# First phase: z of the next batch transposed into the upper half of bank C in slot 5, and the row maxima into a corner of bank B

## The chip, the cores and the metric

The kernel runs on one NeuronCore of a Trainium2 chip. The metric is device time in microseconds of one execution, as the median of several runs. The core's engines run their own instruction streams and meet through semaphores: TensorE (PE; its weight loads are shown apart as PEld), VectorE (DVE), ScalarE (ACT), GpSimd (POOL) and SyncE (SP, which issues most of the transfers). PSUM, the memory that PE writes into, has eight banks of 128 x 512 fp32 words.

## The reference

Three blocks with residuals run over 32 batches of 256 tokens of 128 channels: an attention with 16 heads of 8 channels and rotary embedding followed by a gated feed-forward (the first phase), a windowed attention with a small memory network whose weights take one gradient step (the second), and the same feed-forward again (the third). The first phase is the one that the change touches:

```python
x = x + _L0_attn_a_ref(_layernorm(x), ...)       # inside: z = _ln(x); q, k, v = z @ weights
#   q, k rotated and normalised per head; scores = einsum('bhqd,bhkd->bhqk', qn, kn) / sqrt(8)
#   attn = softmax(scores); a = einsum('bhqk,bhkd->bhqd', attn, v); return a @ out_w + out_b
x = x + _L0_ffn_ref(_layernorm(x), W_r, W_k, W_v, mu_r, mu_k)
```

## The kernel before

The first phase is a software pipeline written out by hand (`phase_a`). Round c is cut into eight slots p = 0 to 7, one for each pair of heads, and each engine has a `body(c)` that says in which slot it issues what. In one round PE works on several batches at once: projections, rotation and normalisation of batch c, scores for the row maxima of batch c-2 (`scores`, L304, into the bank pair psS), shifted scores for the exponentials of batch c-4 (`shifted`, L321, into psE), attention times values (`pv`, L335, into psV), and output projection and feed-forward of batches c-5 and c-6.

In every slot PE first issues `scores(c-2, p)` and `shifted(c-4, p)`. `scores` waits until DVE has finished the row maximum of the slot before (`row_max`, L793), because there is one pair of banks for them. `row_max` in turn waits for the scores. Between the row maxima DVE has other work: the variances and the Newton steps of `rsqrt` in slots 3 to 5, the product `normed` (L858) in slot 6.

Three single banks are shared by the small steps: psA (`proj_q`, `centre`, `ffn_kr`, `ffn_v`), psB (`var` and the small DVE steps of the inverse roots; `hr_t`, L415, fills the whole bank and `normed` reads it) and psC (`out_t`, `fz_t`, `on_t`, `out_proj`, `proj_v`). No two engines may touch a bank at the same time, and the waits in the code are written by bank.

The steps which the change touches, with their lines in the kernel before:

- `z_t(c+1)` on PE, L365: two transposes of the normalised input Z of the next batch, from batch 3 on into the lower half of psA, at the end of slot 4. ACT copies the result to ZT1 (`z_t`, L614) in its slot 4. The readers of ZT1 are `proj_v(c+1)` in slot 7 (L392) and `proj_q` in the next slot 0 (L377, L378).
- `on_t(c-5)` on PE, L435: two transposes of the attention output into the lower half of psC, in slot 5. It waits for ON from DVE, for the copy ZT of batch c+1, and for the four copies of `fz_t(c-6)` out of psC on ACT (L667 and L668, in ACT's slots 3 and 4). ACT copies the result to ONT in its slot 5 (L659), after `spread` (L643, into HX, which `hr_t` transposes in slot 6).
- `ffn_kr(c-6)` on PE, L467 and L470, follows `on_t` in slot 5. It reads FX, which POOL adds up (`mix`, L1055) from the copies of `fz_t`.
- `max_t(c-3)` on PE, L349: one transpose of the collected row maxima into psC, in slot 0 behind `pv(c-5, 3)`. ACT negates and copies it (`max_parts`, L606).

Of the kernel before, what the change touches and what calls it, by code (L numbers as in the profile page):

```python
# [13 lines left out]
ACT = mybir.ActivationFunctionType  # L14
# [5 lines left out]
P = 128  # L20
T = 256
# [44 lines left out]
def phase_a(nc, dram, B, held):  # L66
# [80 lines left out]
    def on(b):  # L147

        return 0 <= b < B
# [130 lines left out]
    def tensor(pe):  # L280
# [62 lines left out]

        def max_t(b):
            wait(pe, "max", b, per=NP)
            wait(pe, "v", b + 3)
            if b >= B - 3:
                wait(pe, "x1", b - 3)
            nc.tensor.transpose(psC[0:32, 0:P], MX[:, b % 2, :], ident[:]).then_inc(S["mxT_ps"], 1)  # L349

        def zt_bank(b):

            return psC if b < 3 else psA

        def z_t(b):
            wait(pe, "z", b)
            if b == 1:
                pe.wait_ge(S["obias"], 1)
            if b == 2:
                wait(pe, "v", b - 1)  # L360
            if b >= 3:
                wait(pe, "square", b - 1)
                wait(pe, "centred", b - 1)
            for t in range(NT):
                mm = nc.tensor.transpose(zt_bank(b)[:, t * P:(t + 1) * P], Z[:, t, :], ident[:])  # L365
            mm.then_inc(S["zT_ps"], 1)
# [13 lines left out]
        def proj_v(b):  # L380
            wait(pe, "zT", b)
            if b == 0:
                pe.wait_ge(S["wall"], 3)
            wait(pe, "x1", b - 6)
            if b < 3:
                wait(pe, "zT", b)
            if b == 3:
                wait(pe, "v", b - 1)
            if 4 <= b < 6:
                wait(pe, "mT", b - 4)  # L390
            for t in range(NT):
                mm = nc.tensor.matmul(psC[:, t * (P + 1):(t + 1) * (P + 1)], ZT1[:, t * P:(t + 1) * P], wall[:, 2 * P:3 * P + 1], start=True, stop=True)  # L392
            mm.then_inc(S["vp_ps"], 1)
# [8 lines left out]
        def var(b):  # L402
            wait(pe, "square", b)
            wait(pe, "normed", b - 1)
            for t in range(NT):
                for k in range(2):
                    mm = nc.tensor.matmul(psB[:, (2 * t + k) * 16:(2 * t + k + 1) * 16], SQ[:, k * T + t * P:k * T + (t + 1) * P], heads_w[:], start=True, stop=True)
            mm.then_inc(S["var_ps"], 1)
# [8 lines left out]

        def out_t(b):
            wait(pe, "ot", b, per=2)
            wait(pe, "mT", b + 2)  # L420
            if b >= B - 2:
                wait(pe, "x1", b - 1)
            for t in range(NT):
                for half in range(2):
                    at = (2 * t + half) * P
                    mm = nc.tensor.transpose(psC[:, at:at + P], OT[:, half, t * P:(t + 1) * P], ident[:])
            mm.then_inc(S["otT_ps"], 1)

        def on_t(b):
            wait(pe, "on", b)  # L430
            wait(pe, "zT", b + 6)
            if b < B - 1:
                wait(pe, "fzT", b - 1, per=4)
            for t in range(NT):
                mm = nc.tensor.transpose(psC[:, t * P:(t + 1) * P], ON[:, t, :], ident[:])  # L435
            mm.then_inc(S["onT_ps"], 1)

        def out_proj(b):
            wait(pe, "onT", b)
            wait(pe, "onT", b)  # L440
            for t in range(NT):
                mm = nc.tensor.matmul(psC[:, t * P:(t + 1) * P], ONT[:, t * P:(t + 1) * P], ow[:], start=True, stop=True)
            mm.then_inc(S["outp_ps"], 1)
# [14 lines left out]
        def ffn_kr(b):  # L458
            if b == 0:
                pe.wait_ge(S["prep"], 3)  # L460
            wait(pe, "square", b + 6)
            wait(pe, "centred", b + 6)
            wait(pe, "zT", b + 7)
            if b >= B - 6:
                wait(pe, "gv", b - 1)
            wait(pe, "mixed", b, per=2, done=1)
            nc.tensor.matmul(psA[:, 0:T], wk_t[:], FX[:, 1, :], start=True, stop=True)  # L467
            wait(pe, "mixed", b, per=2)
            for t in range(NT):
                mm = nc.tensor.matmul(psA[:, T + t * P:T + (t + 1) * P], FX[:, 0, t * P:(t + 1) * P], wr_t[:], start=True, stop=True)  # L470
            mm.then_inc(S["kr_ps"], 1)
# [8 lines left out]
        def body(c):  # L480
            for p in range(NP):
# [5 lines left out]
                if p == 0:  # L487
                    if on(c):
                        proj_q(c)
                    if on(c - 5):  # L490
                        pv(c - 5, 3)
                    if on(c - 3):
                        max_t(c - 3)
                if p == 1:
                    if on(c):
                        centre(c)
# [10 lines left out]
                if p == 4:  # L507
                    if on(c - 4):
                        pv(c - 4, 1)
                    if on(c + 1):  # L510
                        z_t(c + 1)
                if p == 5:
                    if on(c - 5):
                        on_t(c - 5)
                    if on(c - 6):
                        ffn_kr(c - 6)
                if p == 6:
# [63 lines left out]
    def scalar(act):  # L581
# [21 lines left out]
        def max_parts(b):  # L603
            wait(act, "mxT_ps", b)
            wait(act, "ml", b - 1)
            nc.scalar.activation(MT[:], psC[0:32, 0:P], ACT.Copy, scale=-1.0).then_inc(S["mT"], 1)  # L606
            wait_dma(act, max_out, b - 1, dmas=2)
            wait(act, "mT", b)
            nc.scalar.activation(MP[:, 0, :], MT[:], ACT.Copy).then_inc(S["mh"], 1)

        def z_t(b):
            wait(act, "zT_ps", b)
            wait(act, "q_ps", b - 1)
            nc.scalar.activation(ZT1[:], (psC if b < 3 else psA)[:, 0:T], ACT.Copy).then_inc(S["zT"], 1)  # L614

        def proj_v(b):
            wait(act, "vp_ps", b)
# [37 lines left out]

        def on_t(b):
            wait(act, "onT_ps", b)
            wait(act, "outp_ps", b - 1)
            nc.scalar.activation(ONT[:], psC[:, 0:T], ACT.Copy).then_inc(S["onT"], 1)  # L659

# [16 lines left out]
        def body(c):  # L677
            for p in range(NP):
# [14 lines left out]
                if p == 4:  # L693
                    if 0 <= c - 6 < B - 4:
                        fz_t(c - 6, 0)
                    if on(c + 1):
                        z_t(c + 1)
                    if on(c - 4):
                        ot(c - 4, 0)
                if p == 5:  # L700
                    if on(c):
                        spread(c)
                    if on(c - 5):
                        on_t(c - 5)
                if p == 6:
                    if on(c - 6):
                        ffn_kr(c - 6)
# [467 lines left out]
def phase_b(nc, dram, B, held, fixed, A):  # L1175
# [122 lines left out]
    def tensor(pe):  # L1298
# [3 lines left out]
        pe.wait_ge(S["wts"], 1)  # L1302
        pe.wait_ge(S["folds"], 2)
        pe.wait_ge(A["normed"], B)
        nc.tensor.matmul(psM[:], fold[:], w1_t[:], start=True, stop=False)
        nc.tensor.matmul(psM[:], corner[:], b1row[:], start=False, stop=True).then_inc(S["folded_ps"], 1)
        yield -7
# [957 lines left out]
```

## Time and profile before

| what | value |
|---|---|
| median of 3 runs | 1386.79 us |
| profiled execution | 1383.6 us, span 1381.8 us |
| PE busy | 1302.5 us (94% of the span) |
| DVE busy | 1125.4 us (81%) |
| ACT busy | 904.5 us (65%) |
| POOL busy | 503.6 us (36%) |
| first phase | about the first 640 us |

Busy time of PE overlaps: matmuls are pipelined and their ends are modelled, so a start says more than an end. The rows that the argument needs stand in a section of their own below.

### The profile page before, as it was taken

How to read it: one execution, taken by the hardware profiler on the slowest of the kernel's cores; microseconds unless marked ns; L12 is line 12 of the kernel's file. 1: busy time of each engine (PE TensorE's matmuls, PEld its weight loads, DVE VectorE, ACT ScalarE, POOL GpSimd, SP SyncE). 2: the span in 40 equal slices, each digit the busy share in tenths (PEclk: the TensorE clock that was granted, in tenths of full speed). 3: DMA queues.
4: the chain of work that ended last, by engine and by line, in shares of the span. 5: the costliest groups of instructions: out<-in, count | busy, mean ns of one | idle time of the engine just before them, and what ended most of it. 6: DMA issues, size and time to landing. Idle time of an engine off the chain costs nothing.

```text
span 1381.8 us, 33016 instructions
## 1 busy us (share of the span) xinstructions
PE 1302.5 (94%) x10579; PEld 859.7 (62%) x10579; DVE 1125.4 (81%) x2849; ACT 904.5 (65%) x2504; POOL 503.6 (36%) x815
## 2 busy tenths in 40 slices
PE   6889999999999999987899999999999998999996
PEld 5445555555555555544566666666666665888885
DVE  5888988888999988875788888888888875787876
ACT  3268888888888888875456556655665653656563
POOL 5536666666666666532111111111111100233232
PEclk9999999999999999999999999999999999999998
DMA  3323322222233322210100110010000001223230
GB/s 79 78 74 80 83 77 75 68 80 80 80 90 102 102 74 79 64 42 16 32 24 28 32 49 26 26 32 24 28 28 29 20 17 42 77 81 89 81 87 29
DMA packets 101964, 79.62 MB, mean 58 GB/s; under 512 B 13780, under 2 KB 95124, under 8 KB 101796
## 3 DMA queue, kind: packets, MB, share of 16 engines
q1 hardware_dynamic: 100820, 76.99, 20.2%
q8 instruction: 88, 1.44, 0.5%
q10 hardware_dynamic: 976, 0.54, 0.2%
q14 instruction: 80, 0.66, 0.2%
HBM read 49.70 MB, written 27.79 MB: 56 GB/s over the span
## 4 chain that ended last, share of the span: by engine, by line
PE 49%; DVE 1%; issue 1%; ACT 0%; POOL 0%; DMA 0%; POOLq 0%; SPq 0%; DVEq 0%; ACTq 0%
PE b_g L1383 4%; PE b_psZ L1399 4%; PE b_psD L1320 4%; PE b_g L1370 4%; PE b_psZ L1331 4%; PE d_psO L1939 4%; PE d_psH L1931 4%; PE b_psM L1432 2%; PE b_psR L1376 2%; PE b_psL L1361 2%; PE b_psR L1392 2%; PE b_psD L1422 2%; PE b_psM L1444 1%; PE b_psM L1452 1%; PE d_psG L1957 1%
## 5 line engine op out<-in xcount | busy, mean ns | idle before, releaser
L793 DVE TENSOR_REDUCE a_MX<-a_psS 128x4 f32<-128x1024 f32 x248 | 302.7, 1220 | 40.2 <-PE a_psS L304 40.2
L596 ACT ACTIVATE a_PT<-a_psE 128x512 f32<-128x512 f32 x504 | 274.2, 603 | 56.8 <-PE a_psE L321 56.4
L1796 POOL TENSOR_TENSOR b_SWB<-b_b2col,b_SW 128x128 f32<-128x128 f32 x65 | 39.5, 608 | 367.3 <-ACT b_SW L1515 367.3
L335 PE MATMUL a_psV<-a_PT,a_VX 128*32 128x256 f32 x2048 | 138.8, 389 | 0.5 <-ACT a_PT L596 0.5
L1534 ACT ACTIVATE b_TH<-b_psZ 128x512 f32<-128x512 f32 x65 | 38.8, 597 | 128.8 <-PE b_psZ L1331 124.4
L304 PE MATMUL a_psS<-a_KS,a_QS 48*128 48x256 f16 x992 | 97.9, 275 | 20.4 <-DVE a_MX L793 15.9
L321 PE MATMUL a_psE<-a_QS,a_KS 50*128 50x256 bf16 x1008 | 98.0, 271 | 5.6 <-ACT a_PT L596 5.6
L1554 ACT ACTIVATE b_PR<-b_psL,b_mx 128x128 f32<-128x128 f32 x260 | 92.9, 368 | 6.4 <-DVE b_mx L1689 5.5
L335 PEld LDWEIGHTS a_psV<-a_PT,a_VX 128*32 128x32 f32 x2048 | 53.8, 110 | 52.4 <-issue 29.8
L304 PEld LDWEIGHTS a_psS<-a_KS,a_QS 48*128 48x128 bf16 x992 | 29.2, 94 | 89.5 <-DVE a_MX L793 57.1
L1682 DVE SCALAR_TENSOR_TENSOR b_HH<-b_TH,b_psZ 128x512 f32<-128x512 f32 x65 | 44.7, 687 | 43.5 <-ACT b_TH L1534 43.5
L1399 PEld LDWEIGHTS b_psZ<-b_HT,b_w_t 128*128 128x128 f32 x520 | 65.5, 191 | 18.3 <-ACT b_HT L1546 16.2
L1383 PE MATMUL b_g<-b_HH,b_ER 128*128 128x512 f32 x130 | 69.8, 618 | 0.6 <-DVE a_GV L885 0.6
L1399 PE MATMUL b_psZ<-b_HT,b_w_t 128*128 128x128 f32 x520 | 69.1, 276 | 0.9 <-ACT b_HT L1546 0.9
L1320 PE MATMUL b_psD<-b_w,b_ET 128*128 128x512 f32 x130 | 66.9, 596 | 2.0 <-DVE b_ET L1722 1.0
L1370 PE MATMUL b_g<-b_DZ,b_Z 128*128 128x512 f32 x130 | 66.9, 596 | 0.8 <-DVE b_DZ L1665 0.7
L1665 DVE SCALAR_TENSOR_TENSOR b_DZ<-b_U,b_psD 128x512 f32<-128x512 f32 x65 | 44.7, 687 | 26.3 <-PE b_psD L1320 25.3
L1331 PE MATMUL b_psZ<-b_w1f,b_XT 128*128 128x512 f32 x128 | 65.4, 592 | 0.0
L2131 POOL TENSOR_TENSOR d_rs<-d_rs,d_mhalf 128x2 f32<-128x2 f32 x32 | 22.3, 697 | 110.0 <-DVE d_rs L2075 110.0
L1931 PE MATMUL d_psH<-d_ZT,b_W1N 128*128 128x256 f32 x256 | 60.6, 380 | 0.5 <-issue 0.5
L1939 PE MATMUL d_psO<-d_HT,b_W2TN 128*128 128x256 f32 x256 | 60.6, 380 | 0.0
L2033 ACT ACTIVATE d_HT<-d_psH,b_B1N 128x256 f32<-128x256 f32 x128 | 53.6, 470 | 8.3 <-PE d_psH L1931 7.5
(300 smaller groups left out, 3392.5 us busy)
## 6 DMA issues: line engine op xcount, KB each, us to landing
a_KS<-kparts SPq DMA_DIRECT2D x63, 192.0 KB
a_QS<-qparts SPq DMA_DIRECT2D x126, 96.0 KB
qparts<-a_QP SPq DMA_DIRECT2D x64, 96.0 KB, 2.2
a_X<-x_in SPq DMA_DIRECT2D x32, 128.0 KB, 2.4
kparts<-a_KP SPq DMA_DIRECT2D x64, 64.0 KB, 2.1
x<-a_X SPq DMA_DIRECT2D x32, 128.0 KB, 1.8
b_X<-x SPq DMA_DIRECT2D x32, 128.0 KB, 2.9
zT<-b_XT SPq DMA_DIRECT2D x32, 128.0 KB, 1.7
```

The source lines that it names most:

```text
L304: mm = nc.tensor.matmul(score_banks(b, p)[:, s, t, :], QS[rows, b % UK, p, t * P:(t + 1) * P], KS[rows, b % UK, p, :], start=True, stop=True)
L321: mm = nc.tensor.matmul(shifted_bank(b, p, s)[:, kt, :], KS[rows, b % UK, p, kt * P:(kt + 1) * P], QS[rows, b % UK, p, :], start=True, sto ...
L335: mm = nc.tensor.matmul(psV[32 * h:32 * h + 32, 0:T], VX[:, b % UV, kt, at:at + 32], PT[:, gg, kt, h, :], start=(gg == 0 and kt == 0), sto ...
L596: nc.scalar.activation(PT[:, g % 2, :, h + s, :], shifted_bank(b, p, s), ACT.Exp).then_inc(S["exp"], 1)
L793: nc.vector.reduce_max(MX[:, b % 2, :].rearrange("q (s n) -> q s n", s=2)[:, :, 2 * p:2 * p + 2], score_banks(b, p)[:], AX.X).then_inc(S[" ...
L1320: nc.tensor.matmul(psD[:], ET[:, i % 2, :], w2[:], start=True, stop=True).then_inc(S["dh_ps"], 1)
L1331: nc.tensor.matmul(psZ[:], XT[:, b % UN, t * P:(t + 1) * P], w1f[:], start=True, stop=True).then_inc(S["z1_ps"], 1)
L1370: nc.tensor.matmul(g1[:], Z[:, b % UN, t, :], DZ[:, t, :], start=(i == 0), stop=(i == TILES - 1), skip_group_check=True).then_inc(S["dw1_p ...
L1383: nc.tensor.matmul(g2[:], ER[:, i % 2, :], HH[:, i % 2, :], start=(i == 0), stop=(i == TILES - 1), skip_group_check=True)\
L1399: mm = nc.tensor.matmul(psPred, w2_t[:, n, :], HT[:, n, :], start=(n == 0), stop=(n == NC - 1), skip_group_check=True)
L1931: nc.tensor.matmul(psH[n // 2][:, n % 2, :], w1n[:, n * P:(n + 1) * P], ZT[:, b % 3, :], start=True, stop=True).then_inc(S["h_ps"], 1)
L1939: mm = nc.tensor.matmul(psO[:, 0:T], w2tn[:, n, :], HT[:, b % 2, n, :], start=(n == 0), stop=(n == NC - 1))
```

## The change

Three things change, all in the first phase.

1. `z_t` for batches from 3 on goes to the upper half of psC (columns 256 to 511) instead of the lower half of psA. On PE it moves from the end of slot 4 to slot 5, between `on_t` and `ffn_kr`. On ACT its copy moves from slot 4 to slot 5, behind the copy of `on_t`, and `spread` now follows these two.
2. `max_t` goes to columns 256 to 383 of psB, on 32 partitions, instead of psC, and is issued ahead of `pv(c-5, 3)`.
3. The waits follow the banks. `on_t` and `ffn_kr` no longer wait for ZT, nor `out_t` for the copy of the maxima; `out_proj` waits for ZT of batch c+1, `var` for the copy of the maxima, and the copy of ON on ACT for the transposes of z. One wait is added at the first use of a bank by the second phase.

The diff, cut to its core (hunk positions left out):

```diff
         def max_t(b):
             wait(pe, "max", b, per=NP)
-            wait(pe, "v", b + 3)
-            if b >= B - 3:
-                wait(pe, "x1", b - 3)
-            nc.tensor.transpose(psC[0:32, 0:P], MX[:, b % 2, :], ident[:]).then_inc(S["mxT_ps"], 1)
+            wait(pe, "normed", b + 2)
+            nc.tensor.transpose(psB[0:32, T:T + P], MX[:, b % 2, :], ident[:]).then_inc(S["mxT_ps"], 1)
         def zt_bank(b):
-            return psC if b < 3 else psA
+            return psC[:, 0:T] if b < 3 else psC[:, T:2 * T]
         def z_t(b):
             wait(pe, "z", b)
...
             if b >= 3:
-                wait(pe, "square", b - 1)
-                wait(pe, "centred", b - 1)
+                wait(pe, "on", b - 6)
+                wait(pe, "v", b - 1)
...
         def proj_v(b):
...
-            if 4 <= b < 6:
-                wait(pe, "mT", b - 4)
         def var(b):
             wait(pe, "square", b)
             wait(pe, "normed", b - 1)
+            wait(pe, "mT", b - 3)
         def out_t(b):
             wait(pe, "ot", b, per=2)
-            wait(pe, "mT", b + 2)
         def on_t(b):
             wait(pe, "on", b)
-            wait(pe, "zT", b + 6)
             if b < B - 1:
                 wait(pe, "fzT", b - 1, per=4)
         def out_proj(b):
             wait(pe, "onT", b)
-            wait(pe, "onT", b)
+            if b < B - 6:
+                wait(pe, "zT", b + 6)
         def ffn_kr(b):
...
             wait(pe, "square", b + 6)
             wait(pe, "centred", b + 6)
-            wait(pe, "zT", b + 7)
         def body(c):                       # PE
                 if p == 0:
                     if on(c):
                         proj_q(c)
+                    if on(c - 3):
+                        max_t(c - 3)
                     if on(c - 5):
                         pv(c - 5, 3)
-                    if on(c - 3):
-                        max_t(c - 3)
                 if p == 4:
                     if on(c - 4):
                         pv(c - 4, 1)
-                    if on(c + 1):
-                        z_t(c + 1)
                 if p == 5:
                     if on(c - 5):
                         on_t(c - 5)
+                    if on(c + 1):
+                        z_t(c + 1)
                     if on(c - 6):
                         ffn_kr(c - 6)
         def max_parts(b):                  # ACT
-            nc.scalar.activation(MT[:], psC[0:32, 0:P], ACT.Copy, scale=-1.0).then_inc(S["mT"], 1)
+            nc.scalar.activation(MT[:], psB[0:32, T:T + P], ACT.Copy, scale=-1.0).then_inc(S["mT"], 1)
         def z_t(b):
-            nc.scalar.activation(ZT1[:], (psC if b < 3 else psA)[:, 0:T], ACT.Copy).then_inc(S["zT"], 1)
+            nc.scalar.activation(ZT1[:], psC[:, 0:T] if b < 3 else psC[:, T:2 * T], ACT.Copy).then_inc(S["zT"], 1)
         def on_t(b):
             wait(act, "onT_ps", b)
+            if b < B - 6:
+                wait(act, "zT_ps", b + 6)
         def body(c):                       # ACT
                 if p == 4:
                     if 0 <= c - 6 < B - 4:
                         fz_t(c - 6, 0)
-                    if on(c + 1):
-                        z_t(c + 1)
                     if on(c - 4):
                         ot(c - 4, 0)
                 if p == 5:
+                    if on(c - 5):
+                        on_t(c - 5)
+                    if on(c + 1):
+                        z_t(c + 1)
                     if on(c):
                         spread(c)
-                    if on(c - 5):
-                        on_t(c - 5)
         pe.wait_ge(A["normed"], B)         # second phase, first use of psM
+        pe.wait_ge(A["mT"], B)
```

How the instructions stand, in a round of the steady part. On PE, the end of slot 4 and slot 5 in the kernel before (a row that ends in x2 or more is as many instructions; a fp32 matmul shows twice as often in the trace):

```order
L335 MATMUL a_psV<-a_PT,a_VX 32x256 x8
L365 MATMUL a_psA<-a_ident,a_Z 128x128 x2
L304 MATMUL a_psS<-a_KS,a_QS 128x256 x4
L321 MATMUL a_psE<-a_QS,a_KS 128x256 x4
L435 MATMUL a_psC<-a_ident,a_ON 128x128 x2
L467 MATMUL a_psA<-a_FX,a_wk_t 128x256
L470 MATMUL a_psA<-a_wr_t,a_FX 128x128 x2
```

The same place with the change, with its own line numbers (L363 is `z_t`, L430 `on_t`, L462 and L465 `ffn_kr`):

```order
L335 MATMUL a_psV<-a_PT,a_VX 32x256 x8
L304 MATMUL a_psS<-a_KS,a_QS 128x256 x4
L321 MATMUL a_psE<-a_QS,a_KS 128x256 x4
L430 MATMUL a_psC<-a_ident,a_ON 128x128 x2
L363 MATMUL a_psC<-a_ident,a_Z 128x128 x2
L462 MATMUL a_psA<-a_FX,a_wk_t 128x256
L465 MATMUL a_psA<-a_wr_t,a_FX 128x128 x2
```

The two transposes of z went from ahead of the scores of slot 5 to behind the transposes of ON. In the order of issue that is later than before.

On ACT, slots 4 and 5 in the kernel before, from the last `fz_t` copies to the exponentials of slot 6 (L596 are the exponentials, L601 the copy of the attention output):

```order
L667 ACTIVATE a_FC<-a_psC,a_vecs 128x256
L668 ACTIVATE a_FP<-a_psC,a_past 128x255
L614 ACTIVATE a_ZT<-a_psA 128x256
L601 ACTIVATE a_OT<-a_psV 128x256
L596 ACTIVATE a_PT<-a_psE 128x2x256 x2
L643 ACTIVATE a_HX<-a_hr 128x512
L659 ACTIVATE a_ONT<-a_psC 128x256
L596 ACTIVATE a_PT<-a_psE 128x2x256 x2
```

The same place with the change (L656 is the copy of ON, L609 that of z, L638 `spread`):

```order
L664 ACTIVATE a_FC<-a_psC,a_vecs 128x256
L665 ACTIVATE a_FP<-a_psC,a_past 128x255
L596 ACTIVATE a_OT<-a_psV 128x256
L591 ACTIVATE a_PT<-a_psE 128x2x256 x2
L656 ACTIVATE a_ONT<-a_psC 128x256
L609 ACTIVATE a_ZT<-a_psC 128x256
L638 ACTIVATE a_HX<-a_hr 128x512
L591 ACTIVATE a_PT<-a_psE 128x2x256 x2
```

The copy of z went behind the exponentials of slot 5, the copy of ON ahead of `spread`.

## Rows read from the trace of the kernel before

**Rows 1.** PE's waits, 100 to 575 us: total us, times, longest.

```profile
PE a_psS L304 <- DVE a_MX L793: 8.3, 29, 0.8
PE a_psC L435 <- ACT a_ZT L614: 7.8, 25, 0.5
```

**Rows 2.** Timeline of PE, one round: start us, us, instruction, idle before and releaser.

```profile
317.26 0.44 PE L365 MATMUL a_psA<-a_ident,a_Z 128*128 128x128 f32 x2
317.77 0.39 PE L304 MATMUL a_psS<-a_KS,a_QS 48*128 48x256 f16 x4
...
318.68 0.41 PE L435 MATMUL a_psC<-a_ident,a_ON 128*128 128x128 f32 x2 [0.30 <-ACT a_ZT L614]
318.93 0.66 PE L467 MATMUL a_psA<-a_FX,a_wk_t 128*128 128x256 f32 x2
319.42 0.61 PE L470 MATMUL a_psA<-a_wr_t,a_FX 128*128 128x128 f32 x4
319.96 0.39 PE L304 MATMUL a_psS<-a_KS,a_QS 48*128 48x256 f16 x4
...
320.51 1.07 PE L335 MATMUL a_psV<-a_PT,a_VX 128*32 128x256 f32 x16
321.51 0.66 PE L415 MATMUL a_psB<-a_ident,a_HX 128*128 128x128 f32 x4
```

**Rows 3.** Timeline of DVE, same round, its row maxima of slots 4 to 6.

```profile
316.50 1.21 DVE L793 TENSOR_REDUCE a_MX<-a_psS 128x4 f32<-128x1024 f32 x1
...
318.30 1.22 DVE L793 TENSOR_REDUCE a_MX<-a_psS 128x4 f32<-128x1024 f32 x1
...
320.49 1.22 DVE L793 TENSOR_REDUCE a_MX<-a_psS 128x4 f32<-128x1024 f32 x1 [0.57 <-PE a_psS L304]
```

**Rows 4.** Timeline of ACT, same round.

```profile
317.81 0.50 ACT L668 ACTIVATE a_FP<-a_psC,a_past 128x255 f32<-128x255 f32 x1
318.16 0.42 ACT L614 ACTIVATE a_ZT<-a_psA 128x256 f32<-128x256 f32 x1
...
318.69 1.14 ACT L596 ACTIVATE a_PT<-a_psE 128x512 f32<-128x512 f32 x2
319.95 0.63 ACT L643 ACTIVATE a_HX<-a_hr 128x512 f32<-128x512 f32 x1
320.49 0.36 ACT L659 ACTIVATE a_ONT<-a_psC 128x256 f32<-128x256 f32 x1
```

**Rows 5.** Timeline of POOL, same round.

```profile
316.29 0.61 POOL L1034 TENSOR_TENSOR a_Z<-a_Z,a_s 128x256 f32<-128x256 f32 x1
...
318.39 0.72 POOL L1055 TENSOR_TENSOR a_FX<-a_FC,a_FP 128x256 f32<-128x256 f32 x1 [0.80 <-ACT a_FP L668]
```

**Rows 6.** Timeline of PE and ACT in a late round that has no z_t.

```profile
605.34 0.39 PE L304 MATMUL a_psS<-a_KS,a_QS 48*128 48x256 f16 x4 [0.18 <-DVE a_MX L793]
...
605.58 0.49 ACT L668 ACTIVATE a_FP<-a_psC,a_past 128x255 f32<-128x255 f32 x1
...
606.21 0.41 PE L435 MATMUL a_psC<-a_ident,a_ON 128*128 128x128 f32 x2 [0.26 <-ACT a_FP L668]
```

**Rows 7.** Timeline of PE in an early round, z_t with no wait behind it.

```profile
44.63 0.38 PE L365 MATMUL a_psA<-a_ident,a_Z 128*128 128x128 f32 x2
44.94 0.39 PE L304 MATMUL a_psE<-a_KS,a_QS 48*128 48x256 f16 x4
```

**Rows 8.** Timeline of PE and ACT in slot 0: the transpose of the maxima.

```profile
308.87 0.28 PE L349 MATMUL a_psC<-a_ident,a_MX 128*32 128x128 f32 x1
...
309.19 0.27 ACT L606 ACTIVATE a_MT<-a_psC 32x128 f32<-32x128 f32 x1 [0.19 <-PE a_psC L349]
```

**Rows 9.** Stretches: start:end, length; PE, PEld, DVE, ACT, POOL busy (x instructions); PEclk, DMA share, GB/s.

```profile
62.00:64.00 2.00, 0.55 (x2) 0.15 (x2) 1.97 (x5) 0.31 (x1) 0.00 (x0) 1.00 0.20 54
82.00:84.00 2.00, 2.00 (x20) 0.93 (x24) 1.45 (x2) 1.63 (x4) 0.00 (x0) 0.50 0.00 0
...
100.00:200.00 100.00, 94.88 (x966) 56.13 (x966) 89.55 (x207) 84.30 (x202) 61.60 (x99) 1.00 0.27 72
```

**Rows 10.** Timeline of PE, one attention-times-values step at the lower clock.

```profile
82.88 1.93 PE L335 MATMUL a_psV<-a_PT,a_VX 128*32 128x256 f32 x16
```

## Prediction

> **What bounds the kernel now.** The change lies in the first phase, so I looked only at that. I began with the waits of PE over the steady part, 100 to 575 us [rows 1]. Two waits make up almost all of them: 8.3 us on the row maxima of DVE, and 7.8 us in 25 times on the copy of z by ACT, ahead of `on_t`. The second is the one that the change takes away. The most that its removal alone can give is therefore 7.8 us, 0.6% of the time. Next I took one round apart on the timelines, because a wait is worth its length only where nothing else is late behind it.
>
> On PE [rows 2] slot 5 begins with the scores at 317.77. On DVE the row maximum of slot 4 runs from 316.50 for 1.21 us, to 317.71 [rows 3]. So these scores are held by DVE, and start 0.06 after it. The z transposes just ahead of them (317.26) fill time in which PE would wait anyway. From 317.77 on PE itself is the late one: the scores of slot 6 start at 319.96, while DVE had finished the row maximum of slot 5 at 318.30 + 1.22 = 319.52 and then sat idle 0.57 us for PE before the next one [rows 3]. The reader is to see this change of hands: up to 317.77 DVE sets the pace, from there to `hr_t` (321.51) PE does, and what slot 5 of PE becomes longer or shorter by enters the round whole.
>
> **The change part by part.** *The wait of `on_t` on the copy of z.* The trace shows 0.30 us of idle PE, with the copy ending at 318.16 + 0.42 = 318.58 and `on_t` starting at 318.68 [rows 2, 4]. When it goes, `on_t` still waits for the last copy of `fz_t` out of the same bank, and that ends at 317.81 + 0.50 = 318.31 [rows 4]. This is late next. The late rounds, which have no z_t, show it alone: the copy ends at 605.58 + 0.49 = 606.07, `on_t` starts at 606.21, 0.14 later [rows 6]. With the same handover `on_t` starts at 318.31 + 0.14 = 318.45, so the removal gives 0.23 us a round, not 0.30.
>
> *The z transposes in slot 5.* They leave a place where they cost nothing, since the scores of slot 5 stay at 317.77 for DVE, and they enter the part where PE is late. Their cost is a distance from start to start: two transposes of the same shape take 318.93 - 318.68 = 0.25 us from `on_t` to `ffn_kr` [rows 2], and z_t itself takes 44.94 - 44.63 = 0.31 where nothing is waited for behind it [rows 7]. I take the middle, 0.28. Their input is there: POOL ends Z at 316.29 + 0.61 = 316.90 [rows 5]. ON is ready for `on_t` and so for them, and the values of batch c were copied out of the bank in slot 0.
>
> *Slot 5 as a whole.* `ffn_kr` then starts at 318.45 + 0.25 + 0.28 = 318.98 instead of 318.93: 0.05 us later a round. Its second half, L470, also needs FX, which POOL ends at 318.39 + 0.72 = 319.11 [rows 5], and it starts at 319.42 anyway, so that is covered by 0.3 us. Even if all the idle time went and z_t cost its least, a round would gain 0.30 - 0.25 = 0.05; if `on_t` did not move at all, it would lose 0.31.
>
> *ACT's slots 4 and 5.* The same copies in another order. Between 318.16 and 318.69 ACT starts two copies, that of z and another [rows 4], so without the first the exponentials of slot 5 start about half of these 0.53 sooner, at 318.42, and end at 318.42 + 1.14 = 319.56. The copies of ON and z come next. Both wait for z's transposes, which are done at 318.45 + 0.25 + 0.44 = 319.14, so ACT is not held: 0.4 us to spare. The copies take 0.36 and 0.42, which brings `spread` to 320.34 at the latest instead of 319.95, and its end, 0.63 on, to 320.97; `hr_t` needs it at 321.51 [rows 2, 4]. That is the cover, 0.54 us. It costs nothing as long as it holds; if it were used up, each further 0.1 us would add 0.1 to a round. The readers of the copy of z stand behind `hr_t`, over 1 us after it.
>
> *The maxima in slot 0.* One transpose of 0.28 us changes places with a `pv` step; the scores behind the two start when both are done, as before. ACT's 0.19 us of idle time ahead of its copy goes [rows 8], but the exponentials that follow wait for PE's next shifted scores. Nothing. The waits that were added on `var`, `out_proj` and ACT's copy of ON are for work that ended before; those that were taken off `out_t` and `ffn_kr` do not show among PE's waits [rows 1]. The one wait in the second phase comes once, and costs some tenths of a us at most.
>
> *Sum.* 25 rounds [rows 1] of +0.05 us make +1.2 us. The ends: 25 x -0.05 = -1.2 and 25 x +0.31 = +7.8. The sum is made against the profiled execution of 1383.6 us (span 1381.8), which is 3.2 us under the median of 1386.79, so it reads 1384.8 there and **1388.0 us** for the median.
>
> **The rivals.** (a) *Little or no change*, as summed: 1388. (b) *Faster*: PE's own handovers are late in slot 4, not the row maximum, so that the scores of slot 5 start up to 0.30 us sooner without z_t ahead of them, and the `fz_t` copy moves with them. For it speaks that the distance from z_t to these scores, 0.51, is longer than the unhindered 0.31 by 0.20 only [rows 2, 7]. Against it: the row maximum ends 0.06 ahead of them, the late round without z_t waits there for DVE all the same, 0.18 us [rows 6], and the `fz_t` copy has no reason to move. It would give 25 x 0.30 = 7.5 us less, 1379.3. (c) *Slower*: `on_t` does not come sooner, and z_t stands behind it unhidden. This is so from the point at which the last `fz_t` copy ends 0.23 us later than it does now, or at which ACT's copy of ON is held for z's transposes 0.4 + 0.54 + 0.3 us longer than reckoned above, so that `hr_t` waits for HX. The price is 25 x 0.31 = 7.8: 1394.6. The Trainium skill, "Perfetto Trace Analysis", section Matmuls, speaks for this one: independent matmul groups should go round through different PSUM banks, so that one is copied out while the next is written, and here two groups that had two banks now share one. By that rule the sum is 1394.6, by the rows above, where the copy would not start sooner anyway, 1388.0. (d) *The clock.* PE's granted clock was 0.50 at 82 to 84 us, the lower level of 1.2 GHz, and it had begun to fall just after the stretch of 62 to 64 us in which PE was busy 0.55 of 2 us [rows 9]. A `pv` step takes 1.93 us there instead of 1.07 [rows 2, 10]. The change leaves a new gap of 0.4 us on PE in slot 4 of each round. If that brought the lower clock into the steady part, the four `pv` steps of a round alone would cost 4 x 0.86 = 3.4 us, and 25 rounds 86: 1473. Against it: the clock stayed at 1.00 from 100 to 200 us with 5% of the time idle [rows 9], and the gap only moves there from slot 5. The Trainium skill, "TensorE: Matmul & The Clock Gate", section What's actually happening, states that the slow clock is the default and activity lifts it; the trace agrees in that the idle PE lost it. In the early rounds the moved transposes may shift such a stretch by 1 or 2 us either way. (e) *It doesn't do what it says.* In words it is a slot sooner, in the issue order z_t comes later. Since nobody reads the copy before slot 7, that changes no time.
>
> **How the numbers follow.** (a) with (e) 0.75, (b) 0.10, (c) 0.13, (d) 0.02. About 2%, 28 us, is what a measurement here can tell from no change, and (a), (b) and (c) lie within it. Slower by over 2%: 0.03, for (d) and for a stall of ACT of over 1 us a round. Faster by over 2%: 0.01, since no row holds 28 us that the change could free. Within: 0.96. The range takes in the ends of (b) and (c): 1379 to 1396.
>
> **What would show it.** In the profile after, the wait of `on_t` on ACT's copy of z is gone and one on `a_FP` (the copy of `fz_t`) of about 0.1 us stands there; the scores of slot 5 now show an idle time of about 0.4 us on the row maxima; `ffn_kr` starts 1.2 us after these scores, as before; ONT and ZT stand together ahead of HX; DVE's idle 0.57 us in slot 6 stays. The prediction is wrong if the distance from one round to the next changes by more than 0.3 us, if `hr_t` waits for HX, or if the clock falls after 100 us.

## The result and the profile after

| kernel | median, runs | ratio to before, 95% interval | profiled execution, span |
|---|---|---|---|
| before | 1386.76 us, 6 | – | 1383.6 us, 1381.8 us |
| changed | 1380.89 us, 6 (1380.38 to 1383.91) | 0.9959 [0.9945, 0.9973] | 1380.87 us, 1379.1 us |

The change makes the kernel 5.9 us faster, 0.4%. One of the six runs of the kernel before took 2120.62 us and is left out of the ratio. The time lies inside the range and within the 2%, but on the other side of no change from the +1.2 us forecast. The two profiled executions stand only 2.7 us apart, so part of the 5.9 is not in these two traces. The experiments come back to it.

**Where the profiled time went.** I cut both executions at the same instructions: the second matmul of `proj_q` in round 6 and in round 31 of the first phase, and then the third phase's first pass. Up to round 6 there are 106.43 us before and 106.27 after; from round 6 to round 31, 456.89 and 453.49; behind that 818.48 and 819.34. So the gain in the traces is 3.40 us in 25 rounds of the steady part; the 0.86 that is lost again behind lies in the stretch up to the third phase (600.8 and 601.6), which also differs by over 1 us among the experiments. The median distance from one round to the next is 18.24 us before and 18.12 after. The rest of the 3.40, some 0.4, is single rounds that were longer than the median: they add 0.9 us in the kernel before and 0.6 in the changed one.

**Slot 5, where z's transposes now stand.** PE's waits of the changed kernel over 100 to 575 us (total us, times, longest), to be held against [rows 1]:

```profile
PE a_psS L304 <- DVE a_MX L790: 19.0, 53, 0.6
PE a_psA L395 <- DVE a_YS L820: 5.2, 26, 0.5
PE a_psC L430 <- ACT a_FP L665: 0.5, 2, 0.3
```

The wait of `on_t` on the copy of z, 7.8 us, is gone, and in its place only 0.5 us on the copy of `fz_t` are listed. The wait on the row maxima grew from 8.3 to 19.0 us: the time that z's transposes used to fill in slot 4 is idle now. The second line, 0.4 us and one wait in the kernel before, belongs to slot 0, below. One round of PE, slots 5 and 6, against [rows 2]:

```profile
334.10 0.39 PE L304 MATMUL a_psS<-a_KS,a_QS 48*128 48x256 f16 x4 [0.44 <-DVE a_MX L790]
...
334.81 0.41 PE L430 MATMUL a_psC<-a_ident,a_ON 128*128 128x128 f32 x2
335.06 0.38 PE L363 MATMUL a_psC<-a_ident,a_Z 128*128 128x128 f32 x2
335.27 0.60 PE L462 MATMUL a_psA<-a_FX,a_wk_t 128*128 128x256 f32 x2
335.71 0.61 PE L465 MATMUL a_psA<-a_wr_t,a_FX 128*128 128x128 f32 x4
336.25 0.39 PE L304 MATMUL a_psS<-a_KS,a_QS 48*128 48x256 f16 x4
```

The scores of slot 5 still start for DVE, after 0.44 us of idle time, as the forecast had it. `on_t` starts 0.71 us after them; before it was 318.68 - 317.77 = 0.91. That is 0.20 in this round, 0.21 in the median of the rounds, against 0.23 reckoned. What follows is cheaper than reckoned. z_t takes 335.27 - 335.06 = 0.21 from start to start, and `ffn_kr` itself has become shorter: 0.44 from its first line (L462) to its second (L465), where it took 319.42 - 318.93 = 0.49 before. From these scores to those of slot 6 it is 2.15 us now and 319.96 - 317.77 = 2.19 then. The weight loads of the same stretch show what goes with it:

```profile
334.78 0.20 PEld L430 LDWEIGHTS a_psC<-a_ident,a_ON 128*128 128x128 f32 x2 [0.35 <-issue]
334.95 0.25 PEld L363 LDWEIGHTS a_psC<-a_ident,a_Z 128*128 128x128 f32 x2
335.17 0.30 PEld L462 LDWEIGHTS a_psA<-a_FX,a_wk_t 128*128 128x128 f32 x2
335.52 0.60 PEld L465 LDWEIGHTS a_psA<-a_wr_t,a_FX 128*128 128x128 f32 x4
```

The load of `ffn_kr` starts at 335.17, 0.10 us ahead of its matmul, beside z's transposes. In the kernel before, in the round of [rows 2], the same load starts only 0.04 ahead of its matmul at 318.93:

```profile
318.89 0.30 PEld L467 LDWEIGHTS a_psA<-a_FX,a_wk_t 128*128 128x128 f32 x2
```

The second half of `ffn_kr` (L465) loads FX as its weights, which POOL adds up:

```profile
334.74 0.73 POOL L1052 TENSOR_TENSOR a_FX<-a_FC,a_FP 128x256 f32<-128x256 f32 x1 [0.53 <-ACT a_FP L665]
```

FX ends at 334.74 + 0.73 = 335.47, and the load starts 0.05 us later. In the kernel before it started 0.10 after FX (319.21 and 319.11). So FX is now the next late thing in slot 5; e3 below shows what that means.

DVE in the same round, its row maxima of slots 4 to 6, against [rows 3]: the last one still waits for PE, 0.43 us instead of 0.57. DVE had time to spare there, so what PE gains in slot 5 passes through.

```profile
332.83 1.21 DVE L790 TENSOR_REDUCE a_MX<-a_psS 128x4 f32<-128x1024 f32 x1
...
334.74 1.22 DVE L790 TENSOR_REDUCE a_MX<-a_psS 128x4 f32<-128x1024 f32 x1
...
336.78 1.22 DVE L790 TENSOR_REDUCE a_MX<-a_psS 128x4 f32<-128x1024 f32 x1 [0.43 <-PE a_psS L304]
```

ACT, against [rows 4]: the copies of ON and of z stand in a row ahead of HX, which ends at 336.39 + 0.63 = 337.02, in time for `hr_t` at 337.79. ACT's new order costs nothing.

```profile
334.16 0.50 ACT L665 ACTIVATE a_FP<-a_psC,a_past 128x255 f32<-128x255 f32 x1
...
335.74 0.45 ACT L656 ACTIVATE a_ONT<-a_psC 128x256 f32<-128x256 f32 x1
336.00 0.46 ACT L609 ACTIVATE a_ZT<-a_psC 128x256 f32<-128x256 f32 x1
336.39 0.63 ACT L638 ACTIVATE a_HX<-a_hr 128x512 f32<-128x512 f32 x1
```

**Slot 0, which the forecast put at nothing.** PE in slot 0 of the kernel before: the second half of `proj_q`, then `pv`, the transpose of the maxima, and the scores of slot 1; further down the first half of `centre` in slot 1 and the scores of slot 3.

```profile
325.58 0.59 PE L378 MATMUL a_psA<-a_ZT,a_wall 128*128 128x256 f32 x2
326.11 1.07 PE L335 MATMUL a_psV<-a_PT,a_VX 128*32 128x256 f32 x16
327.11 0.28 PE L349 MATMUL a_psC<-a_ident,a_MX 128*32 128x128 f32 x1
327.32 0.39 PE L304 MATMUL a_psS<-a_KS,a_QS 48*128 48x256 f16 x4
...
328.02 1.10 PE L399 MATMUL a_psA<-a_YC,a_centre_w 128*128 128x512 f32 x2
...
332.10 0.39 PE L304 MATMUL a_psS<-a_KS,a_QS 48*128 48x256 f16 x4
```

And of the changed kernel:

```profile
323.75 0.59 PE L376 MATMUL a_psA<-a_ZT,a_wall 128*128 128x256 f32 x2
324.18 0.27 PE L347 MATMUL a_psB<-a_ident,a_MX 128*32 128x128 f32 x1
324.39 1.07 PE L335 MATMUL a_psV<-a_PT,a_VX 128*32 128x256 f32 x16
325.39 0.39 PE L304 MATMUL a_psS<-a_KS,a_QS 48*128 48x256 f16 x4
...
326.19 1.10 PE L395 MATMUL a_psA<-a_YC,a_centre_w 128*128 128x512 f32 x2 [0.19 <-DVE a_YS L820]
...
330.21 0.39 PE L304 MATMUL a_psS<-a_KS,a_QS 48*128 48x256 f16 x4
```

The same three steps take 1.74 us before (0.53 + 1.00 + 0.21) and 1.64 after (0.43 + 0.21 + 1.00). A `pv` step directly behind the projection starts 0.53 after it, although the exponentials that it reads had ended 1.8 us earlier on ACT, at 324.27; the short transpose starts 0.43 after it, and `pv` then costs the 0.21 from the transpose that the scores had cost. So the order is worth 0.10 us on PE. Only part of it goes through, for DVE is busy there with YS. Before:

```profile
327.01 0.86 DVE L823 SCALAR_TENSOR_TENSOR a_YS<-a_psA,a_bcol,a_sinT 128x256 f32<-128x256 f32 x2
327.85 1.23 DVE L793 TENSOR_REDUCE a_MX<-a_psS 128x4 f32<-128x1024 f32 x1
```

After:

```profile
325.18 0.87 DVE L820 SCALAR_TENSOR_TENSOR a_YS<-a_psA,a_bcol,a_sinT 128x256 f32<-128x256 f32 x2
325.96 1.22 DVE L790 TENSOR_REDUCE a_MX<-a_psS 128x4 f32<-128x1024 f32 x1
```

Before, the row maximum started 0.84 after YS, 0.53 after the scores: PE was late. After, it starts 0.78 behind YS and only 0.57 after the scores: 0.06 came through. On PE itself nothing is left of the 0.10, because `centre` waits for YS. It starts 2.44 us after the second half of the projection in both kernels (328.02 - 325.58 and 326.19 - 323.75); the 0.10 is idle time ahead of it now, which makes this wait long enough for the list above. The 0.06 goes by way of DVE, whose row maxima all come that much sooner. PE gets it back at the scores of slot 3, 6.46 us after that second half instead of 6.52 (330.21 - 323.75 and 332.10 - 325.58).

### The profile page after: what moved, and what is told of

Its sections match the earlier page's. It is cut to its first block, busy times and chain, and to the rows that moved or that the text cites. A ratio compares the mean times of both kernels' runs of the same rounds, so it can differ in the third digit from the quotient of the medians.

```text
span 1379.1 us, 32953 instructions
## 1 busy us (share of the span) xinstructions
PE 1294.0 (94%) x10579; PEld 860.4 (62%) x10579; DVE 1124.2 (82%) x2849; ACT 903.4 (66%) x2504; POOL 504.5 (37%) x815
## 4 chain that ended last, share of the span: by engine, by line
PE 49%; DVE 1%; issue 1%; ACT 0%; POOL 0%; DMA 0%; POOLq 0%; SPq 0%; DVEq 0%; ACTq 0%
PE b_g L1381 4%; PE b_psZ L1397 4%; PE b_psD L1318 4%; PE b_g L1368 4%; PE b_psZ L1329 4%; PE d_psO L1937 4%; PE d_psH L1929 4%; PE b_psM L1430 2%; PE b_psR L1374 2%; PE b_psL L1359 2%; PE b_psR L1390 2%; PE b_psD L1420 2%; PE b_psM L1442 1%; PE b_psM L1450 1%; PE d_psG L1955 1%
```

## The experiments

Three theories stood against each other. A: in slot 0 the order of transpose and `pv` is worth 0.06 us a round, in slot 5 the change is worth another 0.05 to 0.08. B: only one of the two places counts. C: the steady rounds are not the cause, and the granted clock in the early rounds makes the difference. (In the expectations below, "theory A" and "rival" mean what each of them says there.) The table holds all runs: the distance of rounds is the median over rounds 7 to 30, and "6 to 31" the whole way from round 6 to round 31, both from the profiled execution. How far such a way is repeated is seen in two pairs: before and e7 have the same steady rounds and differ by 0.32 us, the changed kernel's two executions (e9) by 0.23.

| kernel | round distance | 6 to 31, against before | median us (runs) | ratio to before, 95% |
|---|---|---|---|---|
| before | 18.24 | – | 1386.76 (6) | – |
| changed | 18.12 | -3.40 | 1380.89 (6) | 0.9959 [0.9945, 0.9973] |
| e1_max_only | 18.19 | -1.66 | 1383.63 (11) | 0.9985 [0.9975, 0.9995] |
| e2_z_only | 18.17 | -2.02 | 1381.61 (8) | 0.9975 [0.9963, 0.9987] |
| e3_free_on | 18.17 | -1.84 | 1383.41 (12) | 0.9981 [0.9967, 0.9995] |
| e4_max_free_on | 18.11 | -3.54 | 1382.71 (8) | 0.9970 [0.9956, 0.9983] |
| e5_bank_only | 18.25 | -0.14 | 1382.70 (1) | single run |
| e6_order_only | 18.53 | +6.98 | 1395.16 (1) | single run |
| e7_before_fill | 18.25 | +0.32 | 1385.23 (12) | 0.9996 [0.9983, 1.0008] |
| e8_after_fill | 18.11 | -3.50 | 1378.73 (6) | 0.9950 [0.9935, 0.9966] |
| e9_after_again | 18.11 | -3.63 | 1380.46 (10) | 0.9967 [0.9953, 0.9980] |
| e10_double_z | 18.33 | +1.83 | 1383.51 (1) | single run |

### The two halves apart

**e1_max_only**: the kernel before with the maxima's part alone.

```diff
-            wait(pe, "v", b + 3)
...
-            nc.tensor.transpose(psC[0:32, 0:P], MX[:, b % 2, :], ident[:])...
+            wait(pe, "normed", b + 2)
+            nc.tensor.transpose(psB[0:32, T:T + P], MX[:, b % 2, :], ident[:])...
...
+                    if on(c - 3):
+                        max_t(c - 3)
                     if on(c - 5):
                         pv(c - 5, 3)
-                    if on(c - 3):
-                        max_t(c - 3)
```

> Only the second part: the maxima's transpose in bank B, ahead of pv in slot 0; z as before. Theory A (read from the trace after): on PE the way from proj_q to the scores of slot 1 becomes 0.10 us shorter, of which DVE's sine copies let 0.06 through, so the rounds come every 18.17 us instead of 18.23, about 1.6 us in all. Rival R (the gain is a stretch of lower clock in the early rounds, which this or that order shifts): distance stays at 18.23, the time moves by 0 or by about 3 us.

**e2_z_only**: the changed kernel with the lines of e1 put back as they were before, so that z's part stands alone.

> Only the first part: z into the upper half of bank C in slot 5, the maxima as before. Theory A: from the scores of slot 5 to those of slot 6 2.15 us instead of 2.20, so 18.18 us from round to round, about 1.4 us in all. My prediction on record would say 0.05 us longer, 18.28. Rival R: 18.23, and 0 or about 3 us in all.

Measured: -1.66 us for the maxima and -2.02 for z from round 6 to 31, together -3.68 against -3.40 for the whole change. Both halves count, and they add up within the 0.3 us above, so B falls. PE's waits agree: the kernel with the maxima alone has the new 5.2 us on YS and the old 8.2 us on the copy of z; the one with z alone has 0.4 us on YS, as before, and none on the copy of z.

### Slot 0: bank or order

**e5_bank_only**: e1 with the two steps back in their old order, the new bank kept.

```diff
-                    if on(c - 3):
-                        max_t(c - 3)
                     if on(c - 5):
                         pv(c - 5, 3)
+                    if on(c - 3):
+                        max_t(c - 3)
```

> The kernel before with the maxima's transpose in bank B, but still behind pv. Theory A (the order gives the 0.10 on PE, since pv starts 0.53 us after proj_q's second matmul and the short transpose only 0.43): distance of rounds unchanged, 18.23 us. Rival B (the bank gives it, because ACT's copy is freed): 18.18, as in e1.

**e6_order_only**: the kernel before with the transpose ahead of `pv`, still into bank psC.

> The kernel before with the maxima's transpose ahead of pv, but still in bank C, where it has to wait for the copy of the values on ACT. Theory A: that copy ends about 0.35 us after PE is free, so the transpose, pv and the scores of slot 1 come 0.25 us later than before: distance 18.4 to 18.5 us. Rival B (the order alone is enough and the copy is in time): 18.18.

Measured: the bank alone gives nothing (18.25; in slot 0 again 0.53, 1.00). The order alone costs 0.30 us a round, 7.0 us from round 6 to 31, and its one time is 9.7 us above the median of before beside it (1385.45), a little more than expected. Its slot 0 on PE:

```profile
333.06 0.59 PE L378 MATMUL a_psA<-a_ZT,a_wall 128*128 128x256 f32 x2
333.89 0.27 PE L349 MATMUL a_psC<-a_ident,a_MX 128*32 128x128 f32 x1 [0.24 <-ACT a_VX L627]
334.10 1.07 PE L335 MATMUL a_psV<-a_PT,a_VX 128*32 128x256 f32 x16
335.10 0.39 PE L304 MATMUL a_psS<-a_KS,a_QS 48*128 48x256 f16 x4
```

In psC the transpose has to wait for ACT's copy of the values, and starts 0.83 after the projection instead of 0.43. `pv` waits behind it. So the two edits of slot 0 need each other: the order brings the gain, and the other bank is what allows it.

### Slot 5: is it the removed wait or the moved transposes

**e3_free_on**: the kernel before, where `on_t` no longer waits for the copy of z (it lies in another bank). z stays hidden in slot 4, which by the forecast's own terms should give 0.23 without the price of 0.28.

```diff
         def on_t(b):
             wait(pe, "on", b)
-            wait(pe, "zT", b + 6)
```

> The kernel before with one wait less: on_t no longer waits for the copy of z, z stays in bank A at the end of slot 4; ffn_kr still waits for that copy. Theory A: z's transposes stay hidden in DVE's time, on_t starts 0.23 us sooner at the end of the fz_t copy, ffn_kr about 0.24 sooner at the end of the copy of z; L470 is then held by FX, so 0.15 to 0.24 a round: 18.00 to 18.08, 4 to 6 us in all, more than the change's own slot 5. Rival B (z's transposes behind on_t are a filler that hides the start of ffn_kr after a stall): the gain stays under that of e2, 0.05 a round.

Measured: 18.17, a gain of 0.07 us a round. The expected 0.15 to 0.24 was missed, and so was rival B, for e2 gains no more than e3. The stretch around slot 5 on PE, its weight loads, ACT and POOL shows what took the rest:

```profile
340.25 0.39 PE L304 MATMUL a_psS<-a_KS,a_QS 48*128 48x256 f16 x4
...
340.65 0.42 ACT L613 ACTIVATE a_ZT<-a_psA 128x256 f32<-128x256 f32 x1
...
340.88 0.73 POOL L1054 TENSOR_TENSOR a_FX<-a_FC,a_FP 128x256 f32<-128x256 f32 x1 [0.51 <-ACT a_FP L667]
...
340.94 0.41 PE L434 MATMUL a_psC<-a_ident,a_ON 128*128 128x128 f32 x2
...
341.30 0.30 PEld L466 LDWEIGHTS a_psA<-a_FX,a_wk_t 128*128 128x128 f32 x2 [0.18 <-issue]
341.33 0.67 PE L466 MATMUL a_psA<-a_FX,a_wk_t 128*128 128x256 f32 x2
...
341.66 0.60 PEld L469 LDWEIGHTS a_psA<-a_wr_t,a_FX 128*128 128x128 f32 x4
...
341.84 0.61 PE L469 MATMUL a_psA<-a_wr_t,a_FX 128*128 128x128 f32 x4
```

`on_t` starts at 0.69 after the scores, nearly as in the changed kernel. But `ffn_kr` writes psA, where z still lies, and its first load starts only at 341.30, 0.23 after the copy of z ends (340.65 + 0.42 = 341.07). So one step down the line the same copy is waited for again, and from `on_t` to `ffn_kr` it takes 0.39 instead of 0.25.

That holds the first half. The second half is held by FX. POOL ends it at 340.88 + 0.73 = 341.61; the load that reads it starts 0.05 later, its matmul 0.23 later. The trace gives this 0.05 as the median of rounds 7 to 30, here and in the changed kernel, while it is 0.10 in the kernel before. There the second half started 319.42 - 319.11 = 0.31 after FX. So with `on_t` free, slot 5 could gain 0.31 - 0.23 = 0.08 us and no more as long as FX comes when it does, whether `ffn_kr` waits for z or not.

That is the other half of why the moved transposes are cheap: from `on_t` to the second half of `ffn_kr` it is 0.90 us here, without z_t in between, and 0.90 in the changed kernel, with it. There the transposes fill time in which the second half would have had to wait for FX. I read this hold from the two traces, and did not vary FX by itself.

**e4_max_free_on**: e1 and e3 together.

> e1 and e3 together: z in bank A in slot 4, on_t free of its copy, the maxima in bank B ahead of pv. Theory A: the two gains add, 17.94 to 18.02 us from round to round, 5.5 to 7.5 us under the kernel before and under the changed kernel too by 2 to 4. Rival B: not better than the changed kernel, 18.12.

Measured: 18.11, and -3.54 from round 6 to 31, as much as the whole change and as rival B had it. The hope that it would beat the change was not met: 0.9970 [0.9956, 0.9983] beside 0.9959 [0.9945, 0.9973]. z in slot 4 and z in slot 5 are worth the same, as they must be where FX sets the end of the slot.

**e10_double_z**: the changed kernel, where PE transposes z twice into the same place from batch 7 on. It prices the pair in slot 5.

```diff
-            for t in range(NT):
+            for t in list(range(NT)) * (2 if b >= 7 else 1):
```

> The changed kernel with z's two transposes issued twice in slot 5, from batch 7 on. It measures what one more such pair costs between on_t and ffn_kr. Theory A (a pair costs its start-to-start distance once the weight loads run ahead): 0.21 to 0.22 a round, 18.32 to 18.34 us. My prediction on record would say 0.28: 18.39. If PE had spare time there: 18.12.

```profile
334.92 0.41 PE L430 MATMUL a_psC<-a_ident,a_ON 128*128 128x128 f32 x2
335.17 0.60 PE L363 MATMUL a_psC<-a_ident,a_Z 128*128 128x128 f32 x4
335.60 0.60 PE L462 MATMUL a_psA<-a_FX,a_wk_t 128*128 128x256 f32 x2
336.04 0.61 PE L465 MATMUL a_psA<-a_wr_t,a_FX 128*128 128x128 f32 x4
```

Measured, as expected: four transposes take 0.43, so a pair is worth 0.22, and the round grew from 18.12 to 18.33, by 0.21. What is added to PE's work in slot 5 enters the round whole, as the forecast said: the load of L465 starts 0.24 us after FX here, so FX holds it no more. The price of an added pair is 0.21 and not the 0.28 that I took. The reverse doesn't hold. In the kernel before `on_t` to the second half of `ffn_kr` took 0.74, 0.16 less than the 0.90 of the changed kernel; but with the earlier `on_t` it takes 0.90 without the pair too (e3), so taking the pair out of slot 5 again would gain next to nothing.

### The other part of the 5.9 us: the early rounds

**e9_after_again**: the changed kernel as it is, again.

> The changed kernel once more, beside runs of the kernel before on the same chip, to split the measured 5.9 us. Theory A: rounds 6 to 31 are 3.4 us shorter in the profile, as in the first profile of it, and runs of the two kernels with the same mean granted clock are 3 to 4 us apart; what the medians differ by beyond that goes with the clock. Rival R: runs at the same clock are 5 us or more apart, so that the change saves something outside these rounds too.

Measured: 1380.46 against 1384.69 for the kernel before beside it, 0.9967. The distance 18.11 came out again, while its round 6 began at 110.11 us instead of 106.27. Two stretches of the changed kernel's first execution (start:end, length; busy time of PE, PEld, DVE, ACT, POOL with instructions; granted clock; DMA share; GB/s):

```profile
64.00:68.00 4.00, 2.18 (x10) 1.31 (x10) 3.23 (x6) 0.80 (x2) 0.00 (x0) 0.74 0.01 2
72.00:76.00 4.00, 2.99 (x24) 1.38 (x28) 3.44 (x12) 2.02 (x5) 1.43 (x2) 1.00 0.58 155
```

The same stretches of this second one:

```profile
64.00:68.00 4.00, 2.06 (x12) 1.12 (x13) 3.90 (x8) 1.01 (x2) 0.00 (x0) 1.00 0.08 22
72.00:76.00 4.00, 3.34 (x14) 1.74 (x13) 2.86 (x6) 2.22 (x6) 1.64 (x4) 0.50 0.41 89
```

One and the same kernel has the low clock in other places from one execution to the next. Over all kernels the start of round 6 lies between 103.86 and 111.50 us, and it goes with the mean granted clock of the execution: 0.992 for the two earliest starts (103.86 and 104.19), 0.983 for the latest. The times of all runs show the same. In a fit over 136 timed runs with their clocks, with a level for each kernel and one slope, 0.001 more of mean clock goes with 0.94 us less, and 0.9 us of scatter remain. At the same mean clock of 0.989 the levels are 1384.5 us for before (60 runs), 1380.9 and 1380.4 for the changed kernel's two sets, 1382.4 for e1, 1382.3 for e2, 1382.1 for e3, 1380.6 for e4; those of the altered kernels are uncertain by 0.3 to 0.4. The change is worth 3.6 to 4.1 us there, its halves 2.1 and 2.2. Within that uncertainty these are the sums of the rounds, found a second way, and rival R's 5 us or more did not come. The rest of the 5.9, about 2 us, goes with the clock: the median run of before had 0.987, that of the changed kernel 0.989. This last step is argued and not shown, since the clocks of before in the first comparison are not on record and those of its 60 later runs stand in for them.

**e7_before_fill** and **e8_after_fill**: both kernels with extra matmuls on PE in the early rounds, into a bank that is not read at that time, to keep the clock up.

```diff
-                    keep_busy({2: 1, 3: 1}.get(c, 0), psV[:, 0:T])
+                    keep_busy({2: 1, 3: 1}.get(c, 0) + {(2, 5): 4, (3, 5): 4, (3, 1): 1, (4, 0): 1, (4, 1): 2}.get((c, p), 0), psV[:, 0:T])
...
-            keep_busy(1)
+            keep_busy(6)
```

> The kernel before with dummy matmuls into an idle bank in the early rounds (6 instead of 1 at the end of the opening, 4 more in slot 5 of rounds 2 and 3, one in slot 1 of round 3, 3 in slots 0 and 1 of round 4), where PE waits. Theory A (the spread of 7 us between runs of one kernel is the lower clock in stretches of these rounds): the stretches at the lower clock before 90 us go or become fewer, the runs come closer together, near the best of the kernel before, 1382. Rival C (the spread has another source): the spread stays, the time rises by what the dummies cost, up to 3 us.

> The changed kernel with the same dummy matmuls. Theory A (the change itself is worth 0.12 us a round, 3.1 us in all, and what was measured beyond it is the clock in the early rounds): 3.1 us, 2.5 to 3.7, under e7, near 1379. Rival R (the change is worth the whole 5.7 us by what it does in the early rounds too): 5 to 6 us under e7.

Measured: this pair doesn't settle it. The profiled execution of e7 had a clock of 1.00 from 24 to 104 us, and yet its runs spread over 1382.17 to 1388.28 us, with no gain over before. That is what its rival C had expected. e8 stands 6.5 us under e7, at the same mean clock 5.6. That is the number of its rival R, and not the 3.1 of theory A; from round 6 to 31 the two profiles differ by 3.8. Another 3.8 lies behind round 31, where e7 has 605.3 us up to the third phase and e8 601.2; the other kernels have between 600.8 and 602.3. In the trace of e7 this excess arises at the beginning of the second phase, from 674 to 709 us, and its granted clock was 0.92 from 680 to 700, against 1.00 for before, the changed kernel and e8. So the lower clock comes and goes in this stretch too, which the extra matmuls do not reach. Whether the other runs of e7 are long for the same reason isn't shown, as one execution of e7 was profiled. The comparison without extra matmuls is e9's, and there the number is 4. e8 is faster than before, but not shown to be faster than the changed kernel.

## Why the prediction was wrong

**The maxima in slot 0: "Nothing". This step failed.** I treated the exchange as a sum of two durations, which doesn't depend on the order. It does: `pv` behind the projection starts 0.53 us after it, the transpose 0.43, and all else in the slot stays as long. The trace of before held both numbers. In its rounds 3 and 4 no `pv` runs yet, so the transpose stands directly behind the projection (round 3):

```profile
52.20 0.60 PE L378 MATMUL a_psA<-a_ZT,a_wall 128*128 128x256 f32 x2
52.63 0.27 PE L349 MATMUL a_psC<-a_ident,a_MX 128*32 128x128 f32 x1
```

I did not look at these distances, and gave the term no bounds. It is worth 0.10 on PE, 0.06 of it through DVE, 1.7 us in 25 rounds (e1); e5 and e6 show that it is the order, and that the bank is its condition.

**z's transposes in slot 5: 0.28. This term was mis-sized.** e10 measures 0.21 for an added pair. My two rows, 0.25 from `on_t` to `ffn_kr` and 0.31 in an early round [rows 2, 7], are distances to a *following group*, and hold its own start. The 0.25 came just after a stall, where nothing of the next group was loaded ahead. With z's transposes in between, the loads of `ffn_kr` run further ahead. That the earlier load is what shortens `ffn_kr` from 0.49 to 0.44 fits the rows of PEld, and e10, where the load again starts 0.11 ahead and `ffn_kr` takes 0.44; I did not vary it by itself. So slot 5 came to -0.05 us a round in the median (e2: -2.0 us in all) instead of +0.05.

**The cover of FX: "0.3 us". It was 0.08.** The forecast took the whole distance from the end of FX to the second half of `ffn_kr`, 319.42 - 319.11, as spare. In e3 and in the changed kernel the second half starts 0.23 to 0.24 after FX, with its load 0.05 behind it. So the removed wait could bring 0.08 a round and not 0.23, and the pair then costs next to nothing, instead of 0.28. The forecast's own lower end of -0.05 for this slot was near the measured value, but by luck: it came from 0.30 - 0.25, and the limit is FX.

**Right:** the gain of `on_t`, 0.21 for 0.23 reckoned; the scores of slot 5 held by DVE, with 0.44 us idle for "about 0.4"; the copy of `fz_t` as what `on_t` then waits for (it starts 0.15 after it in the round shown, 0.14 reckoned; most of these waits are too short for the list, which has 0.5 us in all); ACT's new order free; the clock 1.00 from 100 to 575 us. That the early rounds may shift by 1 or 2 us was foreseen too, but for the wrong reason: they do so without any change, and by more. And (d) misread the kernel before in one place: the lower clock at 82 to 84 us does not go back to the stretch of 62 to 64. After that the clock fell to 0.50, but it was 1.00 again from 70 to 78, with PE busy for 6.3 of these 8 us, and fell a second time from 78 on.

**The rivals.** The faster one, (b), had the number, 1379.3, but not the cause: the scores of slot 5 still wait for DVE, and the 0.07 us by which they come sooner in a round is the gain of slot 0. The slower one, (c), did not come: psC now holds both groups, and a round is shorter. With two banks (e3) it is 18.17, with one (e2) 18.17 too, so here, where FX holds the end of the slot in both, the number of banks decides nothing.

**The sum.** +0.05 a round was forecast; -0.12 to -0.14 was measured, -3.4 us in the traces and -3.6 to -4.1 at the same mean clock. About 2 us of the median remain, which go with the clock (theory C). That the time lies inside the range is luck as well: its lower end came from (b), which did not happen. Whether the change itself makes the better clock more frequent stays open: e9 had it again (0.989 in the median), e2 nearly (0.9885), e4 not (0.9875).

## What to carry to other kernels

When two steps change places on an engine that is the late one, compare the start-to-start distances of both orders, not the sum of the durations; a short step behind a long fp32 group can hide the slow start of the next. When a wait is removed, follow every input of the next steps to its end, and count the handover with it: `ffn_kr` waited for the copy of z again in e3, and FX, which looked early by 0.3 us, was early by 0.08. Where two kernels differ by less than the scatter of the early clock, take the distance of the steady rounds from the profile, which came out alike to 0.01 us (18.12 and 18.11) in two executions whose rounds 6 started 3.8 us apart.

## What the hardware showed unexpectedly

- A `pv` step (16 matmuls with 32-column weights) begins 0.53 us after the start of an fp32 128x256 group of two, although the shorter transpose begins after 0.43 and `pv` 0.21 behind that. Its weight loads show 0.33 us of idle time in the kernel before, with no wait to name.
- The same pair of fp32 transposes has three prices: 0.31 from start to start in an early round, 0.21 as an addition to a full queue (e10), and next to nothing where a later step is held by another engine (0.90 us with it in the changed kernel and without it in e3).
- From the end of POOL's FX to the load that reads it as weights it takes 0.05 us, to the matmul behind that load 0.23 (e3). Such a hold is too short to be listed as a wait, and yet it limits slot 5.
- The early clock of one unchanged kernel moves the start of round 6 by nearly 4 us (106.27 and 110.11), and 0.001 of the mean clock of a run goes with 0.94 us.
